# Half-width products in one block per pair, and softmax denominators from sums that GpSimd makes

## The chip, the core and the metric

The kernel runs on one core of a Trainium2 chip. The metric is the device time of one execution in microseconds, the median of several. Its engines work in parallel, each through its own instructions in order: TensorE (PE), VectorE (DVE), ScalarE (ACT), GpSimd (POOL) and SyncE (SP, which starts transfers).

## The reference

Input x is 16 sequences of 512 tokens of 256 numbers. After a layer norm, two branches are computed from the same rows, and the output is x plus both.

- Attention: another layer norm, latents c_q and c_kv of 128 each, then 16 heads of 64 for q, k and v, with rotary turns of q and k; softmax(q·k/8) times v in each head, and an output projection with a residual.
- Experts: 8192 tokens are scored against 8 centroids, and each expert in turn takes its 1024 best remaining tokens; each token then goes through its expert's two-layer network with gelu.

```
scores = einsum('bhqd,bhkd->bhqk', q, k) * scale
attn   = softmax(scores)
out    = einsum('bhqk,bhkd->bhqd', attn, v)
```

All of it is float32. The kernel writes a float32 product as three products of rounded parts (high times high, high times remainder, remainder times high; type fp32r), or as one product of plain float32 operands, which the trace shows as two instructions.

## The kernel before

Four stages follow each other: constants, layer norm and scores, attention (with the routing of the experts spread over it), and the expert networks. The change touches attention alone, `attention_stage`.

Attention works sequence by sequence (16), in each over 8 pairs of heads. `each_pair` runs a loop of seven rounds, each of an even and an odd sequence, and then sequences 14 and 15 written out. g counts the pairs over all sequences (128), p those within one. Each engine has its own `body`, in which the order of work is written out by hand, and counting semaphores join them.

A pair goes through these steps. Two pairs ahead, TensorE makes four projections (`project`, L466: qA, qB, kA, kB), all through one PSUM tile, `xb`; VectorE turns each into `rot` (`rotate`, L861), and GpSimd adds the halves into qr (`sum_q`, L986) and kr (`sum_k`, L993). One pair ahead, ScalarE rounds qr and kr (`rounded`, L650, and `rounded_k`, L664: two casts for qC, one for kA, for each of the two heads, then two for kB), GpSimd makes the remainder of q for head 0 (`q_rest`, L979), VectorE that of q for head 1 (L855) and those of k (`k_rest`, L850). TensorE then multiplies q by k in four blocks of rows (`maxima`, L491) into the PSUM tile `mb`, VectorE takes each block's row maxima (`reduce`, L859) before the next block may start, a transposition (`maxima_rows`, L496) and `row_maxima` (L873) turn them into operand rows, and TensorE computes transposed scores in four blocks kt (`scores`, L508 and L509) in a ring of two PSUM slots, less the maxima. ScalarE takes the exponential of each into `probs` (`exps`, L675), one of two buffers by the pair's parity.

From `probs` come two things, both with 64 columns of the array for each head (half-width products): the product with v (`times_v`, L519, four blocks of 4 instructions) into `po`, and the column sums, as a product with ones (`denominators`, L529, 16 instructions) into `xb`. VectorE transposes the sums (`den_rows`, L881), takes reciprocals (L885) and spreads them (L887), and multiplies (`normalise`, L894) into oT.

Before the change these two lag by one pair: in TensorE's pair p stand `times_v` 0 and 1 of pair p-1, scores 0 and 1, the denominators of p-1, maxima 0, qA, `times_v` 2, maxima 1, qB, scores 2, maxima 2, kA, `times_v` 3, maxima 3, scores 3, kB and `maxima_rows`. At the end of a sequence TensorE waits for the row maxima of the pair to come, makes six of eight output projections (`out_pair`, L544), then the last pair's `times_v` and denominators, then the other two; then the values of the next sequence (`values`, through L431 to L433), which ScalarE copies (L685) before it rounds. Pairs 4 and 5 also carry the next sequence's transposed rows and latents, with a remainder each from GpSimd (`rest`, L974).

Routing rides along in the first seven rounds: in 13 of the 16 pairs of a round VectorE counts (`route_first`), GpSimd sums the counts over the partitions (`sum_partitions`, L1000, a `partition_all_reduce`), and VectorE uses the sum (`route_second`). That is 91 pairs of 128; the other 37 have no such sum. GpSimd's order in a pair is `q_rest` for the pair to come, `sum_partitions`, `sum_q`, `sum_k`, then `rest` in pairs 4 and 5; in the last two sequences it ends with some indirect transfers (L1007). `q_rest` waits for the first kA cast of ScalarE, which waits for the `sum_k` of the pair before.

## Time and profile before

| | |
|---|---|
| median of 3 runs | 3528.72 us (3524.98 to 3530.72) |
| profiled execution, its own time | 3519.53 us |
| its span | 3517.5 us |
| TensorE busy (matmul) | 3150.4 us, 90% |
| VectorE busy | 2330.2 us, 66% |
| ScalarE busy | 1471.8 us, 42% |
| GpSimd busy | 977.2 us, 28% |
| mean granted clock of TensorE | 0.968 of full |

Attention takes the stretch from about 140 to 3050 us of it. Busy time leaves out instructions that set up an engine, so an engine can be taken without being busy here; the idle time before a group, and what ended it ("issue" where nothing seen did), tells of that.

### The profile page before, as it was taken

How to read it: one execution, taken by the hardware profiler on the slowest of the kernel's cores; microseconds unless marked ns; L12 is line 12 of the kernel's file. 1: busy time of each engine (PE TensorE's matmuls, PEld its weight loads, DVE VectorE, ACT ScalarE, POOL GpSimd, SP SyncE). 2: the span in 40 equal slices, each digit the busy share in tenths (PEclk: the TensorE clock that was granted, in tenths of full speed). 3: DMA queues.
4: the chain of work that ended last, by engine and by line, in shares of the span. 5: the costliest groups of instructions: out<-in, count | busy, mean ns of one | idle time of the engine just before them, and what ended most of it. 6: DMA issues, size and time to landing. Idle time of an engine off the chain costs nothing. (4 is left out here: it accounts for less than half of the span.)

```text
span 3517.5 us, 42077 instructions
## 1 busy us (share of the span) xinstructions
PE 3150.4 (90%) x13308; PEld 1782.4 (51%) x13308; DVE 2330.2 (66%) x3435; ACT 1471.8 (42%) x1959; POOL 977.2 (28%) x780
## 2 busy tenths in 40 slices
PE   4589998999999989999999899999999999698888
PEld 1244544454545444545454545454545454387777
DVE  4468585858575858585858576858585747366655
ACT  3444453535344535453535353535344444132222
POOL 2222221212131212221312131312221434354543
PEclk8689999999999999999999999999999999899999
DMA  6300000000000000000000000000000000323231
GB/s 221 131 1 7 13 7 13 7 13 7 13 7 13 7 13 7 13 7 13 7 13 7 13 7 13 7 13 7 13 7 12 7 13 1 93 81 104 79 105 37
DMA packets 77835, 100.94 MB, mean 29 GB/s; under 512 B 16688, under 2 KB 60592, under 8 KB 77360
## 3 DMA queue, kind: packets, MB, share of 16 engines
q1 hardware_dynamic: 67248, 72.97, 6.3%
q0 software_dynamic: 10368, 25.21, 2.2%
q8 instruction: 117, 1.92, 0.2%
q14 instruction: 102, 0.84, 0.1%
HBM read 64.57 MB, written 33.59 MB: 28 GB/s over the span
## 5 line engine op out<-in xcount | busy, mean ns | idle before, releaser
L675 ACT ACTIVATE at_probs<-at_ring 128x1024 f32<-128x1024 f32 x512 | 523.8, 1023 | 725.8 <-PE at_ring L509 722.7
L859 DVE TENSOR_REDUCE at_mx<-at_maxima 128x2 f32<-128x1024 f32 x512 | 621.0, 1213 | 47.0 <-PE at_maxima L491 34.2
L519 PE MATMUL at_out<-at_probs,at_V 128*64 128x512 f32 x2048 | 520.6, 610 | 11.3 <-DVE at_oT L894 11.3
L491 PE MATMUL at_maxima<-at_kA,at_qC 128*128 128x512 f32 x1024 | 379.6, 452 | 103.9 <-DVE at_kA L850 61.2
L529 PE MATMUL at_mixed<-at_probs,ones 128*64 128x512 f32 x2048 | 466.9, 598 | 0.0
L850 DVE TENSOR_TENSOR at_kA<-at_kr,at_kA 64x512 fp32r<-64x512 f32 x256 | 206.5, 806 | 335.4 <-ACT at_kA L662 325.2
L508 PE MATMUL at_ring<-at_qC,at_kA 128*128 128x512 f32 x1024 | 421.9, 412 | 1.4 <-ACT at_V L685 0.3
L986 POOL TENSOR_TENSOR at_qr<-at_rot 128x512 f32<-128x512 f32 x128 | 162.6, 1271 | 922.0 <-issue 604.4
L509 PE MATMUL at_ring<-at_qD,at_kB 72*128 72x512 f32 x1024 | 407.9, 398 | 0.0
L491 PEld LDWEIGHTS at_maxima<-at_kA,at_qC 128*128 128x128 f32 x1024 | 157.2, 191 | 453.6 <-DVE at_mx L859 226.5
L979 POOL TENSOR_TENSOR at_qD<-at_qr,at_qC 64x512 fp32r<-64x512 f32 x128 | 210.3, 1643 | 511.8 <-ACT at_kA L662 511.6
L881 DVE STREAM_TRANSPOSE at_den_t<-at_mixed 128x512 f32<-128x512 f32 x128 | 91.8, 717 | 386.1 <-PE at_mixed L529 384.0
L658 ACT CAST at_qC<-at_qr 64x512 fp32r<-64x512 f32 x256 | 158.0, 617 | 341.1 <-POOL at_qr L986 334.9
L529 PEld LDWEIGHTS at_mixed<-at_probs,ones 128*64 128x64 f32 x2048 | 137.1, 136 | 269.1 <-issue 269.1
L508 PEld LDWEIGHTS at_ring<-at_qC,at_kA 128*128 128x128 f32 x1024 | 194.8, 190 | 146.0 <-DVE at_qD L873 64.2
L544 PE MATMUL at_maxima<-at_wo,at_oT 128*128 128x256 f32 x1024 | 240.1, 394 | 30.2 <-DVE at_qD L873 30.2
L1240 PE MATMUL ff_ps_o<-ff_w,ff_hh 128*128 128x256 f32 x1536 | 210.5, 288 | 43.4 <-DVE ff_hh L1318 43.4
L685 ACT COPY at_V<-at_ring 128x1024 f32<-128x1024 f32 x64 | 64.9, 1015 | 430.6 <-PE at_ring L433 430.6
L544 PEld LDWEIGHTS at_maxima<-at_wo,at_oT 128*128 128x128 f32 x1024 | 196.6, 196 | 79.3 <-DVE at_qD L873 35.4
L1240 PEld LDWEIGHTS ff_ps_o<-ff_w,ff_hh 128*128 128x128 f32 x1536 | 201.9, 192 | 59.3 <-DVE ff_hh L1318 51.4
L519 PEld LDWEIGHTS at_out<-at_probs,at_V 128*64 128x64 f32 x2048 | 115.7, 135 | 222.1 <-issue 178.3
L509 PEld LDWEIGHTS at_ring<-at_qD,at_kB 72*128 72x128 f32 x1024 | 195.4, 191 | 39.4
(162 smaller groups left out, 4829.1 us busy)
## 6 DMA issues: line engine op xcount, KB each, us to landing
rows_scratch<-ln_zb SPq DMA_DIRECT2D x16, 1024.0 KB, 8.5
at_zr<-rows_scratch SPq DMA_DIRECT2D x32, 512.0 KB, 3.4
ff_raw<-in_w SPq DMA_DIRECT2D x16, 1024.0 KB, 8.2
ln_x<-in_x SPq DMA_DIRECT2D x16, 512.0 KB, 3.9
rows_scratch<-at_zr SPq DMA_DIRECT2D x16, 512.0 KB, 3.0
raw_wq<-in_wq SPq DMA_DIRECT2D x1, 1024.0 KB
raw_wk<-in_wk SPq DMA_DIRECT2D x1, 1024.0 KB
at_wo<-in_woT SPq DMA_DIRECT2D x1, 1024.0 KB
```

The source lines that it names most:

```text
L491: last = T.matmul(mb[:, i], qC[:, par, head, q * P:(q + 1) * P], kA[:, par, head], start=True, stop=True)
L508: T.matmul(slot[:, head], kA[:, par, head, keys], qC[:, par, head], start=True, stop=False)
L509: last = T.matmul(slot[:, head], kB[0:DH + MROWS, par, head, keys], qD[0:DH + MROWS, par, head], start=False, stop=True)
L519: last = T.matmul(po[head * DH:(head + 1) * DH], V[:, kt, h * DH:(h + 1) * DH], probs[:, p % 2, kt, head], start=(kt == 0), stop=(kt == TQ ...
L529: last = T.matmul(xb[head * DH:(head + 1) * DH], t["ones"][:, 0:DH], probs[:, p % 2, kt, head], start=(kt == 0), stop=(kt == TQ - 1))
L544: last = T.matmul(mb[:, q // 2, (q % 2) * D:(q % 2 + 1) * D], oT[:, p, q * P:(q + 1) * P], wo[:, p], start=(p == 0 and q % 2 == 0), stop=( ...
L675: A.activation(probs[:, p % 2, kt], ring[ring_local(b, "S", p, kt) % 2][:], ACT.Exp, scale=SCALE).then_inc(ring_read, 1)
L850: V_.tensor_tensor(kA[o, par, head], kr[s], kA[s, par, head].bitcast(F32), ALU.subtract).then_inc(alo_ready, 1)
L859: V_.tensor_reduce(mx[:, 2 * j:2 * j + 2], mb[:], AX.X, ALU.max, negate=True).then_inc(m_read, 1)
L979: G.tensor_tensor(qD[0:DH, p % 2, 0], qr[0:DH], qC[0:DH, p % 2, 0].bitcast(F32), ALU.subtract).then_inc(qlo_ready, 1)
L986: G.tensor_tensor(qr[:], rot[:, 0], rot[:, 1], ALU.add).then_inc(qr_ready, 1)
L1240: last = T.matmul(acc(q), xx, ww, start=(f == 0 and m == 0 and q % 2 == 0), stop=(f == NF - 1 and m == 2), skip_group_check=True)
```

## The change

The denominators no longer take the four blocks of `probs`: GpSimd adds blocks 0 and 1 into `halves[:, 0]` and blocks 2 and 3 into `halves[:, 1]`, each an addition of 128 partitions by 1024, and TensorE multiplies the two sums with ones, 8 instructions for 16. On GpSimd the first addition stands after `sum_partitions`, the second between `sum_q` and `sum_k`.

All half-width products of a pair stand in one block at the end of its own pair: `times_v` 0, 1 and 2, the denominators, `times_v` 3. Scores 2 and 3 move ahead of qB and kA. ScalarE rounds everything for the pair to come before the four exponentials; VectorE makes both remainders of k and its remainder of q at the start of the pair, and normalises after `reduce(1)`. At the end of a sequence the output projections of all eight pairs follow the last block. `den_t` shares the buffer of `rec`, and `posi` that of `ge`, which makes room for `halves`.

```diff
@@ -292,9 +292,10 @@
         qD = sb("qD", [P, 2, 2, S], R)
         mx = sb("mx", [P, MROWS])
         probs = sb("probs", [P, 2, TQ, 2, S])
-        den_t = sb("den_t", [P, S])
+        halves = sb("halves", [P, 2, 2, S])
         rec_col = sb("rec_col", [P, S // 32])
         rec = sb("rec", [P, S])
+        den_t = rec
         oT = sb("oT", [P, PAIRS, S])
 
         v = sb("rt_v", [P, NT])
@@ -311,7 +312,7 @@
         one = sb("rt_one", [P, 8])
         nrem = sb("rt_nrem", [P, 2])
         pos = sb("rt_pos", [P, NT])
-        posi = sb("rt_posi", [P, NT], I32)
+        posi = ge[:, 0].bitcast(I32)
         ring = [c.enter_context(nc.psum_tensor(f"at_ring{i}", [P, 2, S], F32)) for i in range(2)]
         mb = c.enter_context(nc.psum_tensor("at_maxima", [P, 2, S], F32))
         po = c.enter_context(nc.psum_tensor("at_out", [P, S], F32))
@@ -328,6 +329,7 @@
         hi_ready, kb_ready = sem("hi_ready"), sem("kb_ready")
         alo_ready, qlo_ready = sem("alo_ready"), sem("qlo_ready")
         rec_step = sem("rec_step")
+        halves_added = sem("halves_added")
         h32_ready, hhi_ready, hlo_ready = sem("h32_ready"), sem("hhi_ready"), sem("hlo_ready")
         c32_ready, chi_ready, clo_ready = sem("c32_ready"), sem("chi_ready"), sem("clo_ready")
         z_loaded, res_loaded, res_stored, reload = sem("z_loaded"), sem("res_loaded"), sem("res_stored"), sem("reload")
@@ -358,10 +360,10 @@
 
             order = []
             for p in range(PAIRS):
-                order += [("den", p - 1)] if p else []
                 order += [(w, p + 2) for w in ("qA", "qB", "kA", "kB")] if p + 2 < PAIRS or kind != "odd_last" else []
                 order += [("list", j) for j in range(2) if LIST_AT.get((kind, j)) == p]
-            return order + [("den", PAIRS - 1)]
+                order += [("den", p)]
+            return order
 
 
 
@@ -521,13 +523,13 @@
                 if kt == TQ - 1:
                     last.then_inc(pv_full, 1)
 
-            def denominators(b, xs, p):
+            def denominators(b, xs, g, p):
                 pe.wait_ge(x_read, x_at(xs, ("den", p)))
-                pe.wait_ge(ring_read, ring_at(b, "S", p, TQ - 1) + 1)
-                for kt in range(TQ):
+                for half in range(2):
+                    pe.wait_ge(halves_added, 2 * g + half + 1)
                     for head in range(2):
-                        last = T.matmul(xb[head * DH:(head + 1) * DH], t["ones"][:, 0:DH], probs[:, p % 2, kt, head],
-                                        start=(kt == 0), stop=(kt == TQ - 1))
+                        last = T.matmul(xb[head * DH:(head + 1) * DH], t["ones"][:, 0:DH], halves[:, half, head],
+                                        start=(half == 0), stop=(half == 1))
                 last.then_inc(x_full, 1)
 
             def earlier(xs, e, j):
@@ -552,7 +554,6 @@
                 values(b)
                 for p in range(PAIRS):
                     g = PAIRS * b + p
-                    prev = (b, g - 1, p - 1)
                     ahead = not last or p + 2 < PAIRS
                     nxt = not last or p + 1 < PAIRS
 
@@ -564,26 +565,17 @@
                         if nxt:
                             maxima(g + 1, p + 1, j, b)
 
-                    if p:
-                        times_v(*prev, 0)
-                        times_v(*prev, 1)
                     scores(b, g, p, 0)
                     scores(b, g, p, 1)
-                    if p:
-                        denominators(b, xs, p - 1)
                     mxs(0)
                     proj("qA")
-                    if p:
-                        times_v(*prev, 2)
                     mxs(1)
+                    scores(b, g, p, 2)
                     proj("qB")
-                    scores(b, g, p, 2)
                     mxs(2)
+                    scores(b, g, p, 3)
                     proj("kA")
-                    if p:
-                        times_v(*prev, 3)
                     mxs(3)
-                    scores(b, g, p, 3)
                     proj("kB")
                     if nxt:
                         maxima_rows(g + 1)
@@ -594,16 +586,14 @@
                     for j in range(2):
                         if LIST_AT.get((xs[1], j)) == p:
                             earlier(xs, i, j)
+                    for kt in range(TQ - 1):
+                        times_v(b, g, p, kt)
+                    denominators(b, xs, g, p)
+                    times_v(b, g, p, TQ - 1)
 
                 g = PAIRS * b + PAIRS - 1
                 pe.wait_ge(m_rows, g + 1 if last else g + 2)
-                for p in range(PAIRS - 2):
-                    out_pair(b, p)
-                for kt in range(TQ - 1):
-                    times_v(b, g, PAIRS - 1, kt)
-                denominators(b, xs, PAIRS - 1)
-                times_v(b, g, PAIRS - 1, TQ - 1)
-                for p in (PAIRS - 2, PAIRS - 1):
+                for p in range(PAIRS):
                     out_pair(b, p)
 
             pe.wait_ge(start, 1)
@@ -689,12 +679,10 @@
                     done = ring_at(b, "V") if p == 0 else ring_at(b, "S", p - 1, TQ - 1) + 1
                     if nxt:
                         rounded(g + 1, p + 1, 0, done)
+                        rounded(g + 1, p + 1, 1, None)
+                        rounded_k(p + 1)
                     exps(b, g, p, 0)
-                    if nxt:
-                        rounded(g + 1, p + 1, 1, None)
                     exps(b, g, p, 1)
-                    if nxt:
-                        rounded_k(p + 1)
                     exps(b, g, p, 2)
                     exps(b, g, p, 3)
                     if p == 4 and not last:
@@ -878,6 +866,7 @@
                 dve.wait_ge(x_full, x_at(xs, ("den", p)) + 1)
 
 
+                dve.wait_ge(o_done, g + O0)
                 V_.transpose(den_t[:], xb[:]).then_inc(x_read, 1)
 
             def reciprocals(xs, g, p):
@@ -912,23 +901,21 @@
                     route_first(i, xs, last_two, PAIRS * odd + p)
                     if nxt:
                         k_rest(g + 1, p + 1, 0)
+                        k_rest(g + 1, p + 1, 1)
+                        q_rest(g + 1, p + 1)
                     if p:
                         den_rows(xs, g - 1, p - 1)
                     red(0)
-                    if nxt:
-                        k_rest(g + 1, p + 1, 1)
                     turn("qA")
                     if p:
                         reciprocals(xs, g - 1, p - 1)
                     red(1)
+                    if p:
+                        normalise(b, last, g - 1, p - 1)
                     turn("qB")
-                    if nxt:
-                        q_rest(g + 1, p + 1)
                     red(2)
                     turn("kA")
                     red(3)
-                    if p:
-                        normalise(b, last, g - 1, p - 1)
                     turn("kB")
                     if nxt:
                         row_maxima(g + 1, p + 1)
@@ -992,6 +979,14 @@
                     pool.wait_ge(kb_ready, g)
                 G.tensor_tensor(kr[:], rot[:, 2], rot[:, 3], ALU.add).then_inc(kr_ready, 1)
 
+            def add_half(b, xs, g, p, half):
+
+                pool.wait_ge(ring_read, ring_at(b, "S", p, 2 * half + 1) + 1)
+                if half == 0 and not (isinstance(g, int) and g == 0):
+                    pool.wait_ge(x_full, (x_at(xs, ("den", p - 1)) if p else xs[0] - 1) + 1)
+                G.tensor_tensor(halves[:, half], probs[:, p % 2, 2 * half], probs[:, p % 2, 2 * half + 1],
+                                ALU.add).then_inc(halves_added, 1)
+
             def sum_partitions(e, j):
 
                 width = CANDS if 1 <= j <= ROUNDS else 1
@@ -1018,8 +1013,10 @@
                         q_rest(g + 1, p + 1)
                     if not last_two and PAIRS * odd + p < SUMS:
                         sum_partitions(i, PAIRS * odd + p)
+                    add_half(b, xs, g, p, 0)
                     if ahead:
                         sum_q(x_at(xs, ("qB", p + 2)), g + 2)
+                    add_half(b, xs, g, p, 1)
                     if ahead:
                         sum_k(x_at(xs, ("kB", p + 2)), g + 2)
                     if p == 4 and not last:
```

## Rows read from the trace of the kernel before

**Rows 1.** Page, part 2: TensorE busy and its granted clock in tenths, slices of 88 us.

```profile
PE   4589998999999989999999899999999999698888
...
PEclk8689999999999999999999999999999999899999
```

**Rows 2.** TensorE's timeline, one pair without a routing sum (start us, length us, engine, line, operation).

```profile
866.70 0.27 PE L496 MATMUL at_maxima<-ident,at_mx 128*8 128x128 f32 x1
867.14 1.94 PE L519 MATMUL at_out<-at_probs,at_V 128*64 128x512 f32 x8 [0.17 <-DVE at_oT L894]
869.01 0.50 PE L508 MATMUL at_ring<-at_qC,at_kA 128*128 128x512 f32 x1
869.35 0.40 PE L509 MATMUL at_ring<-at_qD,at_kB 72*128 72x512 f32 x1
...
871.07 3.65 PE L529 MATMUL at_mixed<-at_probs,ones 128*64 128x512 f32 x16
...
884.86 0.27 PE L496 MATMUL at_maxima<-ident,at_mx 128*8 128x128 f32 x1
```

**Rows 3.** VectorE's timeline of the same pair.

```profile
866.41 0.68 DVE L894 TENSOR_TENSOR at_oT<-at_out,at_rec 128x512 f32<-128x512 f32 x1
...
875.42 1.23 DVE L859 TENSOR_REDUCE at_mx<-at_maxima 128x2 f32<-128x1024 f32 x1
876.68 0.69 DVE L850 TENSOR_TENSOR at_kA<-at_kr,at_kA 64x512 fp32r<-64x512 f32 x1
...
880.73 0.69 DVE L855 TENSOR_TENSOR at_qD<-at_qr,at_qC 64x512 fp32r<-64x512 f32 x1
```

**Rows 4.** GpSimd's timeline: a pair with a routing sum, then the three that follow.

```profile
811.81 1.27 POOL L993 TENSOR_TENSOR at_kr<-at_rot 128x512 f32<-128x512 f32 x1
813.83 1.77 POOL L979 TENSOR_TENSOR at_qD<-at_qr,at_qC 64x512 fp32r<-64x512 f32 x1 [0.75 <-ACT at_kA L662]
821.39 0.40 POOL L1000 PARTITION_ALL_REDUCE at_rt_tot<-at_rt_cnt  x1 [5.79 <-DVE at_qD L855]
828.58 1.28 POOL L986 TENSOR_TENSOR at_qr<-at_rot 128x512 f32<-128x512 f32 x1 [6.79 <-issue]
...
833.40 1.26 POOL L979 TENSOR_TENSOR at_qD<-at_qr,at_qC 64x512 fp32r<-64x512 f32 x1
...
853.29 1.27 POOL L979 TENSOR_TENSOR at_qD<-at_qr,at_qC 64x512 fp32r<-64x512 f32 x1
...
869.77 1.78 POOL L979 TENSOR_TENSOR at_qD<-at_qr,at_qC 64x512 fp32r<-64x512 f32 x1 [0.73 <-ACT at_kA L662]
```

**Rows 5.** GpSimd's groups by line (count | busy us, mean ns | idle us before).

```profile
L979 POOL TENSOR_TENSOR at_qD<-at_qr,at_qC 64x512 fp32r<-64x512 f32 x128 | 210.3, 1643 | 511.8 <-ACT at_kA L662 511.6
...
L1000 POOL PARTITION_ALL_REDUCE at_rt_tot<-at_rt_cnt x91 | 45.7, 502 | 536.5 <-DVE at_qD L855 267.3 <-DVE at_rot L867 150.8 <-issue 118.3
...
L974 POOL TENSOR_TENSOR at_cl<-at_h,at_cl 128x1024 fp32r<-128x1024 f32 x16 | 37.9, 2370 | 31.8 <-ACT at_cl L648 31.8
```

**Rows 6.** GpSimd's waits, 211.6 to 2707 us (us in total, times, longest us).

```profile
POOL at_qr L986 <- issue: 604.4, 86, 7.8
```

**Rows 7.** Timelines of TensorE and GpSimd across the end of a sequence.

```profile
350.82 10.63 PE L544 MATMUL at_maxima<-at_wo,at_oT 128*128 128x256 f32 x48 [2.01 <-DVE at_qD L873]
...
368.40 3.87 PE L544 MATMUL at_maxima<-at_wo,at_oT 128*128 128x256 f32 x16
371.92 0.58 PE L431 MATMUL at_ring<-at_wv,at_cl 128*128 128x512 f32 x1
...
380.90 1.79 POOL L979 TENSOR_TENSOR at_qD<-at_qr,at_qC 64x512 fp32r<-64x512 f32 x1 [26.78 <-ACT at_kA L662]
```

**Rows 8.** VectorE's timeline, a k remainder while GpSimd works.

```profile
1013.38 2.17 DVE L850 TENSOR_TENSOR at_kA<-at_kr,at_kA 64x512 fp32r<-64x512 f32 x1 [2.83 <-ACT at_kA L662]
```

**Rows 9.** GpSimd's timeline, first sum for q in sequences 0 and 14.

```profile
219.30 1.27 POOL L986 TENSOR_TENSOR at_qr<-at_rot 128x512 f32<-128x512 f32 x1 [7.22 <-issue]
...
2713.47 1.28 POOL L986 TENSOR_TENSOR at_qr<-at_rot 128x512 f32<-128x512 f32 x1 [5.73 <-DVE at_qD L855]
```

## Prediction before the run

> **What bounds it now.** I read the page first: in attention TensorE is busy nine tenths or more of nearly every slice, at nearly full clock [rows 1]. So fewer products look like less time. Then I read one pair's timeline, to see whether TensorE's own work sets its length. A pair without a routing sum takes 18.16 us from one `maxima_rows` to the next [rows 2]. It has two parts. First TensorE works alone: `times_v` 0 and 1, scores 0 and 1, denominators, maxima 0, up to the first reduction at 875.42 [rows 3]: 8.72 us. Then VectorE works nearly without a gap from there to the next `maxima_rows`: four reductions, each waited for by the next maxima, and what stands between them: 9.44 us. TensorE's other products hide beside that. The reader is to see that a pair is a loop through two engines, and that only what stands in its part counts.
>
> Third, GpSimd, which the page calls 28% busy. Its timeline says otherwise [rows 4]: a routing sum is recorded with 0.40 us, but it starts 5.79 us after the operation before it ended, and the next one starts 6.79 us after it, put down to "issue". Over all 91 sums the wait before is 536.5/91 = 5.90 us and the sum 0.50 us [rows 5]; the wait behind is 604.4/86 = 7.03 us, 7.8 at most [rows 6]. Where a pair has no such sum, `sum_q` is released by VectorE's remainder instead. I take it that GpSimd changes its program before the sum and back behind it, and is taken for 5.90 + 0.50 + 7.03 = 13.43 us in 91 of 128 pairs.
>
> GpSimd's operations also form a ring from pair to pair: `sum_k` releases ScalarE's cast of kA, the cast releases `q_rest`, and the sum, `sum_q` and `sum_k` follow in order. Before the change that ring is 1.64 + 13.43 + 1.28 + 1.27 + 0.75 = 18.4 us [rows 4, 5]: as long as the pair. There is nothing to spare on GpSimd in a routing pair.
>
> **The change, pair without a routing sum.** The denominators lose 8 of 16 instructions of 3.65/16 = 0.23 us [rows 2], 1.8 us. But TensorE's own part doesn't shrink by that: `times_v` 2 and 3 (8 instructions), so far hidden beside the reductions, move into it. It has 32 instructions before and after. What goes is two of four changes between full and half width, 0.34 instead of 0.23 us at the first product behind one (869.01 to 869.35 [rows 2]), so 0.2 us, and the 0.17 us in which `times_v` 0 waited for `normalise` [rows 2]: 8.72 becomes 8.35. VectorE's part loses a remainder of k and one of q (0.69 each) and takes in `normalise` (0.68) [rows 3]: 9.44 becomes 8.74. Sum 17.1, 1.1 us less. Three remainders of 0.69 us and the den transposition now stand in TensorE's part, 8.35 us long: hidden as long as ScalarE's casts come; if not, qA is late next, since `xb` is held until `den_rows`. ScalarE's casts before the exponentials cost nothing: scores 2 and 3 wait for them, and TensorE's half-width block covers them. The second addition (2.37 us, the 128 by 1024 subtraction [rows 5]) follows the last exponential. Between scores 3 and the product that needs it stand 8 full-width products and 16 half-width ones, 24 x 0.23 = 5.5 us at least, which leaves 3.1 us for the exponential and the handovers: hidden.
>
> At the end of a sequence the block covers TensorE's wait of 2.01 us for the row maxima [rows 7], and the denominators save 1.8: 3.8 us. Sequences 14 and 15 have no routing sum: 14 x 1.1 + 2 x 3.8 = 23 us less. Their indirect transfers stay behind `sum_k`; GpSimd has slack there.
>
> **The change, pair with a routing sum.** Two additions of 2.37 us join the ring, since the second stands ahead of `sum_k`: 18.4 + 4.74 = 23.11 us, against 17.1 for the loop of TensorE and VectorE. So GpSimd sets these pairs. Nothing hides the additions: behind them wait `sum_q` and `sum_k`, behind those ScalarE's casts, `q_rest` and the next sum, and on TensorE the second half of the denominators, with `times_v` 3, the next scores and all that follows.
>
> A price that no row shows as it will be is that of VectorE and GpSimd in each other's way. A k remainder took 2.17 instead of 0.69 us while GpSimd worked [rows 3, 8], and `q_rest` 1.77 instead of 1.26 us when VectorE was there first [rows 4]. On the ring only the delay of GpSimd counts: at least nothing (GpSimd first), at most about 0.5 us for each of four operations, 2.0. VectorE's large two-input operations besides the remainders number one a pair, so I take 0.2: a routing pair takes 23.3 us. The Trainium skill (SBUF — State Buffer, Who interferes with whom) states that a VectorE instruction with two SBUF inputs and a GpSimd one that reads SBUF exclude each other for the whole instruction; by it alone, with 0.69 us of VectorE ahead of each of four operations, the pair would be 2.8 longer and the sum 250 us higher. The trace agrees that they exclude each other, but not that it happens each time.
>
> **The sum.** A round of two sequences, from one `sum_q` to the same one a round later, takes (2713.47 - 219.30)/7 = 356.3 us now [rows 9]. After:
> - even sequence, 8 routing pairs, to the end of its last addition: 8 x 23.3, plus the two `rest` of 2.37, less the stretch from `sum_k` to `q_rest` (811.81 to 813.83 [rows 4], 2.02): 189.1;
> - odd sequence: 5 x 23.3 + 2.37, then two pairs without a sum (833.40 to 869.77 [rows 4], 36.4, less 2.2) and a last one of 17.1 - 2.02: 168.2;
> - from the last addition to the next `q_rest`: 4 instructions of denominators, 4 of `times_v`, two changes of width 2.1; 64 output products at 3.52/16 each, 14.1; values, copies and casts from 371.92 to 380.90, 9.0 [rows 7]: 25.2, twice, 50.3.
>
> Together 407.6, which is 51.3 more, times seven 359 us. 3519.5 + 359 - 23 = 3855 us, against the profiled execution's own 3519.5. The median of the runs is 9 us above it, so 3864.
>
> **Rivals.**
> - *The wait around a routing sum is not GpSimd's time*, and the additions fit into it. For it speaks the page: 28% busy, and the first wait often put down to VectorE. Then every pair goes by the loop of 17.1: 13 x 6.2 us less in a round, 327; 3519.5 - 205 - 23, and 9: 3300 us. It decides once a routing pair is under 19.6 us, that is, with a sum under 9.7 us. Against it: the wait behind averages 7.03 us with a longest of 7.8, and nothing seen ends it in 86 of 91 places [rows 6].
> - *TensorE's clock falls.* It will be idle a quarter of a routing pair or more. The second slice of the page has it half busy at 0.6 of its clock [rows 1], a mix of 1.2 and 2.4 GHz. At 1.2 GHz throughout, TensorE's own part of 8.35 us doubles, with that of VectorE some 25.5 us or, where products between the reductions show too, 27.5: 4.2 us more in 91 pairs, at most 4250; I take half of it, 4060. Against it: such pairs still hold 60 instructions of 0.23 us, 14 us, and a slower TensorE is also busier; 6 us of slack take up much. The Trainium skill (TensorE: Matmul & The Clock Gate, Part 1) says that an idle array is put to 1.2 GHz; the low clock in the half-busy slice agrees.
> - *VectorE becomes the bound*, as four operations (both k remainders, one for q, the comparison of routing) each wait out an addition of 2.37 us: 9.5 us against 6.2 of slack, 3.3 more a pair, 4160 us. Against it: only the comparison meets the additions in time.
>
> **Chances and range.** Forecast 0.70, no GpSimd bound 0.13, lower clock 0.12, VectorE 0.05. A change under 0.2%, 7 us, can't be told from none here. Within the forecast a routing pair lies between 22.3 us (`q_rest` 1.26, sum 5.79 + 0.40 + 6.79 [rows 4], nothing in the way) and 24.5 (another 1.2 of the 2.0 above): 3773 to 3973. The range goes on to 4030 for part of the clock case and down to 3750. Faster 0.13, within 0.2% 0.01 (only a routing pair of 19.6 gives that), slower 0.86.
>
> **What would show it.** Right: GpSimd's timeline in routing pairs without a gap but the 0.75 us, `sum_q` to `sum_q` near 23.3 us; TensorE's denominators waiting for `halves`; pairs of the last two sequences near 17.1 us; the clock still above 0.9 in them. Wrong: routing pairs under 20 us, an addition over 3 us, a wait behind the sum that shrinks, or a granted clock near 0.6 in routing pairs. If the last sequences don't come under 18.2, the loop of two engines was misread.

## The result and the profile after

The changed kernel took 3863.54 us (median of 4 runs, 3862.96 to 3864.93) against 3529.12 (3524.98 to 3530.72) for the kernel before in the same comparison: 1.095 of it, 95% interval 1.0931 to 1.0969. It is slower by 334 us; the forecast was 3864. The profiled execution took 3863.91 us, its span is 3861.8, and the mean granted clock fell from 0.968 to 0.900.

Parts 1 and 2 of its page, which answer to [rows 1], and two groups of part 5, which answer to [rows 5] (L987 is the new addition, L995 the routing sum):

```profile
PE 3075.4 (80%) x12284; PEld 1812.5 (47%) x12284; DVE 2516.8 (65%) x3435; ACT 1462.0 (38%) x1959; POOL 1577.9 (41%) x1036
...
PE   4577888777878787878777887778777999868898
...
PEclk8688899988998898889888889889898999989999
...
L987 POOL TENSOR_TENSOR at_halves<-at_probs 128x1024 f32<-128x1024 f32 x256 | 607.0, 2371 | 745.8 <-issue 560.8
...
L995 POOL PARTITION_ALL_REDUCE at_rt_tot<-at_rt_cnt x91 | 43.1, 474 | 539.1 <-issue 414.3
```

TensorE has dropped from nine tenths to seven or eight. GpSimd, which now sets the pace, is called 41% busy: its two program changes are not busy time. They stand as idle time before L995 (539.1/91 = 5.92 us each; 5.90 before [rows 5]) and before L987, the operation behind the sum now. GpSimd's timeline of a pair with a routing sum, to be held against [rows 4]:

```profile
616.79 1.79 POOL L966 TENSOR_TENSOR at_qD<-at_qr,at_qC 64x512 fp32r<-64x512 f32 x1 [26.41 <-ACT at_kA L652]
624.33 0.40 POOL L995 PARTITION_ALL_REDUCE at_rt_tot<-at_rt_cnt  x1 [5.75 <-issue]
632.08 2.33 POOL L987 TENSOR_TENSOR at_halves<-at_probs 128x1024 f32<-128x1024 f32 x1 [7.34 <-issue]
634.38 1.26 POOL L973 TENSOR_TENSOR at_qr<-at_rot 128x512 f32<-128x512 f32 x1
635.60 2.33 POOL L987 TENSOR_TENSOR at_halves<-at_probs 128x1024 f32<-128x1024 f32 x1
637.90 1.25 POOL L980 TENSOR_TENSOR at_kr<-at_rot 128x512 f32<-128x512 f32 x1
639.88 1.26 POOL L966 TENSOR_TENSOR at_qD<-at_qr,at_qC 64x512 fp32r<-64x512 f32 x1 [0.73 <-ACT at_kA L652]
```

From `q_rest` to `q_rest` it takes 23.09 us, without a gap but ScalarE's 0.73 and the two changes of 5.75 and 7.34. Here is what TensorE does at the end of that stretch (timeline), and two of the waits between 220 and 2900 us (us in total, times, longest):

```profile
634.46 1.08 PE L531 MATMUL at_mixed<-at_halves,ones 128*64 128x512 f32 x4 [2.37 <-POOL at_halves L987]
...
637.99 1.98 PE L531 MATMUL at_mixed<-at_halves,ones 128*64 128x512 f32 x4 [2.45 <-POOL at_halves L987]
```

```profile
POOL at_halves L987 <- issue: 539.4, 76, 7.7
...
PE at_mixed L531 <- POOL at_halves L987: 339.4, 165, 3.1
```

The half-width block is held up twice, once for each of GpSimd's sums of two tiles. Between 220 and 2900 us that is 339.4 us of waiting in which TensorE has nothing else to do, since scores, maxima and projections come behind the block in its program. GpSimd's wait behind the sum is 539.4/76 = 7.10 us; it was 7.03 [rows 6]. It has not shrunk, so the additions did not fit into it.

The round, from GpSimd's timeline, as [rows 9]:

```profile
223.37 1.26 POOL L973 TENSOR_TENSOR at_qr<-at_rot 128x512 f32<-128x512 f32 x1
...
3081.58 1.28 POOL L973 TENSOR_TENSOR at_qr<-at_rot 128x512 f32<-128x512 f32 x1 [1.99 <-DVE at_rot L855]
```

(3081.58 - 223.37)/7 = 408.3 us against 356.3. The spans differ by 3861.8 - 3517.5 = 344.3 us: 4.1 before the first of these rows, 364.0 in the seven rounds, 23.8 less behind the last.

A pair of the last two sequences, without a routing sum, from one `maxima_rows` (L498) to the next, on TensorE, and VectorE's first reduction in it; these answer to [rows 2] and [rows 3]:

```profile
3246.99 0.27 PE L498 MATMUL at_maxima<-ident,at_mx 128*8 128x128 f32 x1 [0.17 <-DVE at_mx L847]
3247.20 2.79 PE L521 MATMUL at_out<-at_probs,at_V 128*64 128x512 f32 x12
3249.82 1.89 PE L531 MATMUL at_mixed<-at_halves,ones 128*64 128x512 f32 x8
3251.54 1.03 PE L521 MATMUL at_out<-at_probs,at_V 128*64 128x512 f32 x4
3252.50 0.50 PE L510 MATMUL at_ring<-at_qC,at_kA 128*128 128x512 f32 x1
...
3263.53 0.27 PE L498 MATMUL at_maxima<-ident,at_mx 128*8 128x128 f32 x1 [0.27 <-DVE at_mx L847]
```

```profile
3255.13 1.22 DVE L847 TENSOR_REDUCE at_mx<-at_maxima 128x2 f32<-128x1024 f32 x1 [1.51 <-PE at_maxima L493]
```

The block is in one piece, without a wait, and the pair takes 16.54 us instead of 18.16. There the change does what it is for.

### The profile page after: what moved, and what is told of

The parts are those of the page before. It is cut to its first block and busy times, and to the rows that moved or that the text cites. A ratio compares the mean times of both kernels' runs of the same rounds, so it can differ in the third digit from the quotient of the medians.

```text
span 3861.8 us, 40779 instructions
## 1 busy us (share of the span) xinstructions
PE 3075.4 (80%) x12284; PEld 1812.5 (47%) x12284; DVE 2516.8 (65%) x3435; ACT 1462.0 (38%) x1959; POOL 1577.9 (41%) x1036
## 5 line engine op out<-in xcount | busy, mean ns | idle before, releaser
L987 POOL TENSOR_TENSOR at_halves<-at_probs 128x1024 f32<-128x1024 f32 x256 | 607.0, 2371 | 745.8 <-issue 560.8
L531 PE MATMUL at_mixed<-at_halves,ones 128*64 128x512 f32 x1024 | 349.0, 777 | 354.0 <-POOL at_halves L987 354.0
L521 PE MATMUL at_out<-at_probs,at_V 128*64 128x512 f32 x2048 | 559.5, 671 | 0.0
L510 PE MATMUL at_ring<-at_qC,at_kA 128*128 128x512 f32 x1024 | 448.7, 438 | 0.7 <-ACT at_V L675 0.3
L511 PE MATMUL at_ring<-at_qD,at_kB 72*128 72x512 f32 x1024 | 426.1, 416 | 0.0
L966 POOL TENSOR_TENSOR at_qD<-at_qr,at_qC 64x512 fp32r<-64x512 f32 x128 | 206.2, 1611 | 452.4 <-ACT at_kA L652 452.1
L531 PEld LDWEIGHTS at_mixed<-at_halves,ones 128*64 128x64 f32 x1024 | 67.8, 157 | 566.6 <-POOL at_halves L987 343.5
L510 PEld LDWEIGHTS at_ring<-at_qC,at_kA 128*128 128x128 f32 x1024 | 211.7, 207 | 204.0 <-issue 152.5
L521 PEld LDWEIGHTS at_out<-at_probs,at_V 128*64 128x64 f32 x2048 | 150.6, 151 | 288.0 <-issue 270.5
L995 POOL PARTITION_ALL_REDUCE at_rt_tot<-at_rt_cnt x91 | 43.1, 474 | 539.1 <-issue 414.3
L652 ACT CAST at_kA<-at_kr 64x512 fp32r<-64x512 f32 x256 | 157.8, 616 | 249.9 <-POOL at_kr L980 248.1
```

The source lines that it names most:

```text
L510: T.matmul(slot[:, head], kA[:, par, head, keys], qC[:, par, head], start=True, stop=False)
L511: last = T.matmul(slot[:, head], kB[0:DH + MROWS, par, head, keys], qD[0:DH + MROWS, par, head], start=False, stop=True)
L521: last = T.matmul(po[head * DH:(head + 1) * DH], V[:, kt, h * DH:(h + 1) * DH], probs[:, p % 2, kt, head], start=(kt == 0), stop=(kt == TQ ...
L531: last = T.matmul(xb[head * DH:(head + 1) * DH], t["ones"][:, 0:DH], halves[:, half, head], start=(half == 0), stop=(half == 1))
L966: G.tensor_tensor(qD[0:DH, p % 2, 0], qr[0:DH], qC[0:DH, p % 2, 0].bitcast(F32), ALU.subtract).then_inc(qlo_ready, 1)
L987: G.tensor_tensor(halves[:, half], probs[:, p % 2, 2 * half], probs[:, p % 2, 2 * half + 1], ALU.add).then_inc(halves_added, 1)
```

## The experiments

The theory: GpSimd's ring sets the routing pairs, because a routing sum costs it 13.4 us and the two additions 4.7 on top. The rivals: those 13.4 us are something else's time; the clock; VectorE. Each experiment is a diff against the changed kernel unless another is named; e1 to e4 ran beside one set of runs of the kernel before (3529.20 us), e5 to e8 beside another (3523.11), e9 and e10 beside a third (3520.72). e6, e7, e9 and e10 do spare work that nothing reads; e4, e5 and e8 compute the routing sums by another engine; none leaves work out.

### e1: the new order alone

The denominators are made from the four probability tiles again, 16 products; GpSimd makes no additions.

```diff
-                for half in range(2):
-                    pe.wait_ge(halves_added, 2 * g + half + 1)
+                pe.wait_ge(ring_read, ring_at(b, "S", p, TQ - 1) + 1)
+                for kt in range(TQ):
...
-                    add_half(b, xs, g, p, 0)
...
-                    add_half(b, xs, g, p, 1)
```

> The new order of work on all engines, but the denominators again from the four blocks of probabilities (16 instructions), and no additions on GpSimd. Theory (GpSimd's ring sets routing pairs of the changed kernel): the ring is 18.4 us again, the loop of TensorE and VectorE 16.55 + 8 x 0.23 = 18.4 us; 3500 to 3540 us, as before. Rival (the order of work, or its effect on TensorE's clock, costs the time): routing pairs stay over 21 us, 3700 us or more.

3573.77 us (3568.91 to 3590.16), 1.0141 of the kernel before (1.011 to 1.0172): the additions are by far the most of the loss (290 of 334 us), but the order costs 45 us, which neither the theory (3500 to 3540) nor the rival (3700 or more) had. Pairs without a sum take 18.27 us, where they took 18.16, so the new order alone gives them nothing: the 1.7 us that they win in the changed kernel are the eight products fewer (8 x 0.22). Whether the additions would have won the same in the old order was not run. From `q_rest` to `q_rest`, the routing pairs without a `rest` take 18.7 to 20.5 us, median 19.7, where the kernel before has 18.0 to 19.4, median 18.5. GpSimd's timeline, and VectorE's row for the second half of the rotated q:

```profile
770.26 1.78 POOL L966 TENSOR_TENSOR at_qD<-at_qr,at_qC 64x512 fp32r<-64x512 f32 x1 [0.75 <-ACT at_kA L652]
777.91 0.49 POOL L995 PARTITION_ALL_REDUCE at_rt_tot<-at_rt_cnt  x1 [5.87 <-issue]
786.48 1.26 POOL L973 TENSOR_TENSOR at_qr<-at_rot 128x512 f32<-128x512 f32 x1 [8.08 <-issue]
...
789.73 1.79 POOL L966 TENSOR_TENSOR at_qD<-at_qr,at_qC 64x512 fp32r<-64x512 f32 x1 [0.75 <-ACT at_kA L652]
```

```profile
778.41 0.67 DVE L855 TENSOR_TENSOR at_rot<-at_mixed,at_sin 128x512 f32<-128x512 f32 x1
```

The start of GpSimd's program change, in the view of line 973 between 777 and 788 us:

```profile
L973 POOLq MODIFY_POOL_CONFIG  x2: 11/11/11, 779.3 to 779.3; - x2
```

The wait behind the sum is 8.08 us, not 7.0; over all 91 sums it averages 8.25, where it was 7.07. The sum ended at 778.40; the half that `sum_q` reads was ready at 779.08; `sum_q` started 7.40 us after that, and the change stands at 779.3, not at the sum's end. This gave a new theory: GpSimd turns back to its other program only when its next operation may start, so what that operation waits for is paid ahead of the 7 us, not inside them. e9 tests it.

### e2: one addition

The first sum of two tiles stays; tiles 2 and 3 go to TensorE as they are, 12 products.

```diff
-                for half in range(2):
-                    pe.wait_ge(halves_added, 2 * g + half + 1)
+                pe.wait_ge(halves_added, g + 1)
...
+                for kt in (2, 3):
...
-                    add_half(b, xs, g, p, 1)
```

> GpSimd adds blocks 0 and 1 only; blocks 2 and 3 go through the product with ones directly (12 instructions in all). Theory: a routing pair loses exactly one addition of 2.37 us, 23.2 to 20.8; other pairs and the ends of the sequences gain 4 x 0.23 us; 3864 - 91 x 2.37 + about 40 = 3690 us. Rival (contention of VectorE and GpSimd, or a clock that falls with waiting): not in proportion; 3600 or less where the first addition did little harm, 3750 or more where one is enough.

3667.12 us (3663.63 to 3675.29), 1.0391 (1.0373 to 1.0408). Routing pairs without a `rest` take 20.9 us in the median, for instance 21.17 from `q_rest` at 647.96 to 669.13. So from none to one to two additions: 3574, 3667, 3864. In the medians of the routing pair the steps are 1.2 us (19.7 to 20.9) and 2.3 us (20.9 to 23.2), not 2.37 each: the first addition stands where e1 waited for `sum_q`'s input, and takes up that wait, which is 1.03 us on average.

### e3: the additions behind `sum_k`

In routing pairs both additions are issued behind `sum_k`, so that nothing of the chain through ScalarE's casts waits for them.

```diff
-                    add_half(b, xs, g, p, 0)
+                    late = not last_two and PAIRS * odd + p < SUMS
+                    if not late:
+                        add_half(b, xs, g, p, 0)
...
+                    if late:
+                        add_half(b, xs, g, p, 0)
+                        add_half(b, xs, g, p, 1)
```

> In routing pairs both additions stand behind the sum for k instead of ahead of it. Theory (the ring is GpSimd's own time, whatever its order): only the 0.75 us goes in which it waited for the cast of kA, since that now runs beside an addition; 22.4 us a routing pair, 3864 - 68 = 3796 us. Rival (what costs is that k and its casts come late): both come 4.7 us earlier and the pairs fall towards 19 us, 3480 to 3600 us.

4167.04 us (4156.28 to 4174.14), 1.1817 (1.1795 to 1.184). Neither the theory (3796) nor the rival (3480 to 3600) had this. Routing pairs without a `rest` take 23.5 to 27.4 us, median 26.5. GpSimd's timeline, its program change as the trace dates it (group of one line, 712 to 726 us), VectorE's row for the second half of q, and TensorE's denominators:

```profile
705.40 1.71 POOL L966 TENSOR_TENSOR at_qD<-at_qr,at_qC 64x512 fp32r<-64x512 f32 x1
712.97 0.49 POOL L995 PARTITION_ALL_REDUCE at_rt_tot<-at_rt_cnt  x1 [5.86 <-issue]
724.52 1.25 POOL L973 TENSOR_TENSOR at_qr<-at_rot 128x512 f32<-128x512 f32 x1 [11.06 <-issue]
...
726.96 5.09 POOL L987 TENSOR_TENSOR at_halves<-at_probs 128x1024 f32<-128x1024 f32 x2
732.01 1.72 POOL L966 TENSOR_TENSOR at_qD<-at_qr,at_qC 64x512 fp32r<-64x512 f32 x1
```

```profile
L973 POOLq MODIFY_POOL_CONFIG  x2: 11/11/11, 717.4 to 717.4; - x2
```

```profile
716.50 0.67 DVE L855 TENSOR_TENSOR at_rot<-at_mixed,at_sin 128x512 f32<-128x512 f32 x1
```

```profile
729.44 1.97 PE L531 MATMUL at_mixed<-at_halves,ones 128*64 128x512 f32 x4 [6.04 <-POOL at_halves L987]
...
732.11 1.98 PE L531 MATMUL at_mixed<-at_halves,ones 128*64 128x512 f32 x4 [0.70 <-POOL at_halves L987]
```

The sum ended at 713.46. The program change stands at 717.4, right behind the end of the rotated half at 717.17, and `sum_q` starts 7.1 us later: the change back is again held until the next operation's input is there, here for 3.7 us. And the additions are not free behind `sum_k`: TensorE's denominators wait 6.04 us for them, and behind those come the scores, the maxima and, 11.7 us after the last addition of a pair, the rotated q of the next. Ring: 11.7 + 7.35 + `sum_q`, `sum_k` and the additions 7.6 = 26.6 us. Moving an operation off one cycle put it on a longer one. On that longer ring stands TensorE, so here its clock counts too: behind the wait of 6.04 us, eight half-width products take 3.61 us (732.11 to 735.72), where twelve of them take 2.79 at 747.55. That is some 2 of the 11.7 us.

### e4: the routing sums on TensorE

The counts times a tile of ones give the sum over partitions in every partition; VectorE copies it out of PSUM. GpSimd keeps the additions and has no sum any more. This is the changed kernel's order with the 13.4 us taken away.

```diff
+            def routing_sum(xs, e, k, p):
+                width = CANDS if 1 <= k <= ROUNDS else 1
+                pe.wait_ge(x_read, x_at(xs, ("sum", p)))
+                pe.wait_ge(rt_count, SUMS * e + k + 1)
+                T.matmul(xb[:, 0:width], t["ones"][:], cnt[:, 0:width], start=True, stop=True).then_inc(x_full, 1)
...
+                        if kt == 0 and not last_two and PAIRS * odd + p < SUMS:
+                            routing_sum(xs, i, PAIRS * odd + p, p)
...
+                dve.wait_ge(x_full, n + 1)
+                V_.tensor_copy(tot[:, 0:width], xb[:, 0:width]).then_inc(x_read, 1)
...
-                    if not last_two and PAIRS * odd + p < SUMS:
-                        sum_partitions(i, PAIRS * odd + p)
```

> The changed kernel with the 91 routing sums made by TensorE: a product of the counts with ones behind the first product with v, and a copy by VectorE. GpSimd keeps both additions. Theory (a routing sum takes 13.4 us of GpSimd): its work in a pair falls from 22.5 to 9 us, and the loop of TensorE and VectorE, 16.6 us and up to 1 us for the sum, the copy and VectorE's waits for additions, sets every pair; 3864 - 91 x 5.8 = 3336 us. Rival (those waits aren't GpSimd's time, and the additions cost by themselves): over 3700 us.

3340.42 us (3337.06 to 3342.74), 0.9465 of the kernel before (0.9449 to 0.948), 523 us below the changed kernel. GpSimd's timeline of a pair of the kind that took 23.09 us:

```profile
721.33 1.26 POOL L984 TENSOR_TENSOR at_qD<-at_qr,at_qC 64x512 fp32r<-64x512 f32 x1 [0.73 <-ACT at_kA L662]
727.82 2.38 POOL L1005 TENSOR_TENSOR at_halves<-at_probs 128x1024 f32<-128x1024 f32 x1 [5.22 <-PE at_mixed L436]
732.48 1.29 POOL L991 TENSOR_TENSOR at_qr<-at_rot 128x512 f32<-128x512 f32 x1 [2.29 <-DVE at_rot L873]
733.98 2.37 POOL L1005 TENSOR_TENSOR at_halves<-at_probs 128x1024 f32<-128x1024 f32 x1 [0.21 <-ACT at_probs L675]
...
738.30 1.26 POOL L984 TENSOR_TENSOR at_qD<-at_qr,at_qC 64x512 fp32r<-64x512 f32 x1 [0.73 <-ACT at_kA L662]
```

16.97 us, and the same additions now wait for ScalarE's exponentials (the first is put down to TensorE, but the second exponential ended at 727.66). The additions alone are not too much for GpSimd; together with the sums they are. What the sums cost elsewhere: two TensorE rows of 0.26 us and a copy of 0.17 us.

### e5: the same in the kernel before

The edit of e4, made in the kernel before, with TensorE's sum at the end of the pair.

```diff
+                    if not last_two and PAIRS * odd + p < SUMS:
+                        routing_sum(xs, i, PAIRS * odd + p, p)
```

> The kernel before with the 91 routing sums made by TensorE at the end of the pair, nothing else. GpSimd is then free for 13 us of such a pair. Theory (in the kernel before GpSimd's ring of 18.4 us and the loop of TensorE and VectorE of 18.2 us were equally long): little is won, a routing pair goes from about 18.6 to 18.2 us, and TensorE's wait for VectorE's last turn ahead of the sum gives up to 1 us back; 3480 to 3560 us. Rival (GpSimd alone held routing pairs back): 3440 us or less.

3555.17 us (3546.97 to 3555.79), 1.0091 (1.0067 to 1.0115). So the gain of e4 is neither the one part nor the other. Without GpSimd's sums the old order gets no faster, for its pair is set by the loop of TensorE and VectorE (19.17 us with the added sum in it, 18.17 without one), which was as long as the ring: two bounds at one length. The run does not measure the missing sums alone: where TensorE's sum stands, it first waits 0.84 us for VectorE's last turn, and so it lengthens the loop by 1.0 us. With that given back in 91 pairs it would be 3464 us, an estimate, 59 below its own runs of the kernel before and still far above e4. In these runs only the additions and the missing sums together shorten both.

### e6: a second sum behind the first

```diff
+                G.partition_all_reduce(one[:, 7:8], cnt[:, 0:1], P, RADD)
```

> The changed kernel with a second sum over the partitions (of one count, into a spare column) right ahead of each routing sum, so that the program of GpSimd is changed as often as before and the summing is done twice. Theory (the 13.4 us are two changes of program, in and back out): the second sum adds 0.5 to 2 us to 91 pairs, 3910 to 4050 us. Rival (each sum takes 13.4 us by itself): 5080 us.

3888.37 us (3885.67 to 3894.91), 1.1047 (1.1021 to 1.1073): 25 us more than the changed kernel, or 31 when each is set against its own runs of the kernel before, so 0.27 to 0.34 us for each of 91 spare sums, less than the 0.5 expected at least, and far from 13.4. GpSimd's timeline:

```profile
648.86 0.40 POOL L995 PARTITION_ALL_REDUCE at_rt_one<-at_rt_cnt  x1 [5.85 <-issue]
649.18 0.56 POOL L996 PARTITION_ALL_REDUCE at_rt_tot<-at_rt_cnt  x1
657.19 2.33 POOL L987 TENSOR_TENSOR at_halves<-at_probs 128x1024 f32<-128x1024 f32 x1 [7.45 <-issue]
```

A second sum follows with no gap, 0.32 us behind the start of the first. The price is for the change between kinds of operation, 5.9 us there and 7.1 to 7.5 back, not for the sum. The Trainium skill (GPSIMD Engine Reference, 2.1 Instruction dispatch) states a load of about 6 us, with no instruction of its own in the profile, at the first call of a freshly loaded kernel; the trace agrees in size, with 5.9 us ahead of each of the 91 sums and not of the first alone, and it shows a second and longer wait on the way back.

### e7: filler products against the clock

```diff
+                for n in range(FILL if routing else 0):
+                    T.matmul(xb[:], wq[:, 0, 0, 0:P], wv[:, 0, 0:S], start=True, stop=True)
```

Ten products stand ahead of the denominators in routing pairs, where TensorE waits anyway.

> The changed kernel with ten full-width products of constant operands in each routing pair, written to the tile of the denominators before these, where TensorE waits some 2.4 us for the first addition. They keep TensorE busy and its clock up. Theory (GpSimd sets these pairs): 3864 us within 10, with a mean clock over 0.92. Rival (the lower clock costs part of the time): 3800 us or less.

3857.70 us (3856.78 to 3859.20), 1.0958 (1.0935 to 1.098), and the granted clock is 0.935 instead of 0.900. TensorE's timeline: the ten fill the first wait, the second stays.

```profile
650.84 2.58 PE L531 MATMUL at_mixed<-at_wv,at_wq 128*128 128x512 f32 x10
653.36 1.08 PE L535 MATMUL at_mixed<-at_halves,ones 128*64 128x512 f32 x4
656.63 1.98 PE L535 MATMUL at_mixed<-at_halves,ones 128*64 128x512 f32 x4 [2.20 <-POOL at_halves L991]
```

That is 6 us less than the changed kernel, and nothing when each is set against its own runs of the kernel before (334.6 and 334.4 us above them). The lower clock is real, and the half of its fall that the fillers take back (0.968 before, 0.900, 0.935) was worth 6 us at most. The other half was not tested; it falls on an engine with slack, since in the routing pair shown above GpSimd has no gap in which it waits for TensorE.

### e8: `normalise` earlier, on top of e4

```diff
+                        reciprocals(xs, g - 1, p - 1)
+                        normalise(b, last, g - 1, p - 1)
...
-                    if p:
-                        reciprocals(xs, g - 1, p - 1)
...
-                    if p:
-                        normalise(b, last, g - 1, p - 1)
```

Both go ahead of the pair's first reduction, into time in which VectorE waits.

> The kernel with the routing sums on TensorE, and VectorE's reciprocals and normalisation right behind the transposition of the denominators, ahead of the first reduction, where VectorE waited 1.5 us for the first maxima. Theory (a pair is now TensorE's part plus VectorE's from the first reduction to the transposed maxima): 1.5 us of VectorE's work leave its part, 16.5 to 17.0 us a pair fall by 0.8 to 1.5; 3340 - 128 x 1.0 = 3210 us. Rival (TensorE's products between the maxima are long enough to hold it up by themselves): within 20 us of 3340.

3480.22 us (3478.93 to 3484.20), 0.9889 (0.9868 to 0.991): 140 us worse than e4, which had 0.9465, and neither what the theory (3210) nor what the rival (within 20 of 3340) had. Most pairs of the last two sequences shrink as meant, 16.53 to 15.94 us. In routing pairs VectorE has no such time: after the routing step it comes late. Its timeline, and TensorE's beside it:

```profile
770.37 1.71 DVE L758 TENSOR_TENSOR at_rt_ge<-at_rt_v,at_rt_cand 128x448 f32<-128x448 f32 x1
...
776.77 0.69 DVE L901 TENSOR_TENSOR at_oT<-at_out,at_rec 128x512 f32<-128x512 f32 x1
777.38 1.21 DVE L865 TENSOR_REDUCE at_mx<-at_maxima 128x2 f32<-128x1024 f32 x1
```

```profile
775.43 0.62 PE L494 MATMUL at_maxima<-at_kA,at_qC 128*128 128x512 f32 x2
...
778.64 0.73 PE L494 MATMUL at_maxima<-at_kA,at_qC 128*128 128x512 f32 x2 [1.89 <-DVE at_mx L865]
```

Such a pair takes 17.56 us instead of 17.0. Added up over the seven rounds against e4, the routing pairs within a sequence take 65 us more, those with a `rest` 43, and the 14 pairs behind the last sum of a round 35. Many of these last 19 to 25 us; in the one from 851.17 to 872.16 TensorE's products are 0.63 us long from 861.28 to 865.97, and the granted clock is 0.83 from 850 to 870 us. A wait and the lower clock seem to feed each other there; that was seen, not shown, and why these pairs and not others stays open.

### e9 and e10: a small operation behind the sum

An addition of one column of constants stands right behind each routing sum, so that GpSimd's next operation waits for nothing. e9 is e1 with it, e10 the kernel before with it.

```diff
+                G.tensor_tensor(one[:, 7:8], t["ident"][:, 0:1], t["ident"][:, 1:2], ALU.add)
```

> The kernel with the new order and no additions, and right behind each routing sum a one-column addition of constants on GpSimd that waits for nothing. In the kernel without it, sum_q came 7.4 us after VectorE's turn of qB had ended. Theory (GpSimd changes its program back only once the next operation that needs it may start, so that sum_q paid for the change after its own wait): the small addition starts the change at once, beside that wait, and a routing pair falls from 19.5 us towards the 18.3 of the others; 3574 - 91 x 1.1 = 3474 us. Rival (the change back starts right behind the sum anyway, and sum_q waits for something else): unchanged or 10 us slower, 3574 to 3590 us.

> The kernel before with the same small addition behind each routing sum. Its routing pairs take about 18.6 us, with 18.4 for GpSimd's ring if the change back is never late, and 18.2 for the other loop. Theory: at most 0.4 us of 91 pairs is won, less the small addition; 3490 to 3535 us. Rival (it has no such waiting): 3530 to 3550 us.

e9: 3495.69 us (3491.66 to 3500.18), 0.9929 (0.9909 to 0.9949): 25 us below its own runs of the kernel before, where e1 was 45 above its own. Its GpSimd timeline, and the start of the change back in the view of line 996 between 741 and 750 us:

```profile
741.88 0.49 POOL L995 PARTITION_ALL_REDUCE at_rt_tot<-at_rt_cnt  x1 [5.97 <-issue]
749.28 0.18 POOL L996 TENSOR_TENSOR at_rt_one<-ident 128x1 f32<-128x1 f32 x1 [6.92 <-issue]
749.43 1.26 POOL L973 TENSOR_TENSOR at_qr<-at_rot 128x512 f32<-128x512 f32 x1
```

```profile
L996 POOLq MODIFY_POOL_CONFIG  x2: 83/83/83, 742.3 to 742.4; - x2
```

The wait is 6.92 us again, where it was 8.08, and (25 + 45)/91 = 0.77 us for each sum. The traces date the change back itself. Over all 91 sums it stands 1.03 us behind the sum's end on average in e1 and 3.27 in e3, and within 0.1 us of that end at every sum in e9 and in the changed kernel; from it to the next operation it takes 7.0 to 7.2 us on average in each of them. The theory of the held change back stands. e10: 3526.83 us (3519.15 to 3531.66), 1.0017 (1.0005 to 1.0028), 6 us more and no gain: in the old order that input was there by the end of the sum (0.02 us late on average). So the 45 us of e1 were this wait, and without it the order brings 25 us. These come at the ends of the sequences: over the seven rounds of e9 the 14 steps across an end are 38 us shorter than before (in both kernels from `q_rest` to `q_rest`), and the pairs themselves 12 us longer.

## Why the prediction was right, and where not

**What sets the pair.** Right, and shown from both sides. GpSimd's timeline is full (23.09 us), the denominators wait for the halves, leaving one addition to TensorE takes 196 us away, moving the sums off GpSimd 523. That 28% busy hid a full engine was the step on which the sign hung.

**13.43 us around a routing sum.** Right as a cost: 5.92 + 0.47 + 7.10 = 13.49 measured. e6 shows that it is two program changes. But the prediction took the 7.03 behind the sum as a fixed time that starts at the sum's end. It starts when the next operation may start (e1, e3, e9). In the changed kernel this did no harm, since the next operation there is the first addition, whose tiles are ready.

**The ring, 23.3 us.** Right: routing pairs lie between 22.6 and 24.0, median 23.2, those with a `rest` between 24.3 and 25.4, median 24.8, so a `rest` adds 1.6 us and not the 2.37 of the working. The 0.2 us for GpSimd and VectorE in each other's way fits too, but they collide more than that shows. It is VectorE that waits: the routing comparison averages 1389 ns (L740; 710 in the kernel before), and a two-input operation of 64 columns behind an addition 2.31 us (L733, at 632.18). GpSimd's additions stay at 2371 ns, 2.76 us at most; of its operations `q_rest` is held up, by no more than before (1611 ns on average, 1643 before). By the rule of the Trainium skill (SBUF — State Buffer, Who interferes with whom), with GpSimd behind VectorE four times a pair, the pair would have been 2.8 us longer; the trace agrees that the two exclude each other, but at the additions with GpSimd first. So VectorE as the bound came no nearer: what it waits, it has in slack.

**A pair without a sum, 17.1 us.** Direction right, and the term mis-sized: 16.54 measured, 1.6 us less than before instead of 1.1. TensorE's part is 8.14 (not 8.35), for the 24 products of the block, from 3247.20 to 3252.50, take 0.221 us each, where I had priced 0.23. VectorE's is 8.40 (not 8.74), and 0.29 us of that lie at the pair's end: from the third turn to the transposition it is 1.98 us (3261.55 to 3263.53), where it was 2.27 (882.59 to 884.86). Before the change `times_v` 3 and scores 3 stood there in TensorE's order, which the working had as hidden; that they are the reason is likely and was not tested.

**The round.** 408.3 against 407.6, but made of misses that cancel. From the first to the last `q_rest` of an even sequence (616.79 to 781.41) it is 164.6 us, where the working gives 167.8. In the odd one the step over the two pairs behind the last sum is 37.1 instead of 34.2 (947.16 to 984.28), and across its end 42.2 instead of 40.3. These two pairs took 36.4 before, so they won nothing: the 1.1 us each were read from a pair without routing work, and here VectorE still ends a round of routing (964.54 to 970.40). The five routing pairs (118.8) and the end of the even one (46.9) were right within 0.4.

**The last two sequences.** 23 us less forecast. From the last `sum_q` row above to the end of the span it is 23.8, so this term held, by luck in part: the pairs gave more than forecast (14 x 1.6 = 22.4 us, not 15.4) and the rest of the stretch less (1.4, not 7.6).

**The sum.** The terms gave 359 - 23 = 336 us more; the spans differ by 344.3. Of the miss 4.1 us are ahead of the first round, 5 in the seven rounds. I also added 9 us for the median above the profiled execution; after the change there is no such distance (3863.54 and 3863.91). These two misses cancel, so the working was good to about 9 us and no better than that.

**The clock.** The sign asked for above 0.9 "in them", which can be read of routing pairs or of the last sequences. In routing pairs it was 0.88 from 616 to 782 us and 0.86 from 820 to 900, so there this step failed by its own mark, and the page has the clock in attention at eight and nine tenths where [rows 1] had nine; from 3150 to 3400 us it was 0.95. The reason given against the rival, that slack takes it up, held as far as it was tested: 6 us at most for half of the fall (e7), not 200.

**What wasn't foreseen** was that a new order by itself can cost through GpSimd (e1). I had the order as a gain of TensorE's that the ring only hides in routing pairs, and did not ask what `sum_q` would wait for behind the sum.

## What to carry to other kernels

Read an engine's timeline, not its busy share: an engine at 28% was full in its routing pairs, with gaps of 6 and 7 us put down to nothing or to an engine that had long been done. Before work is moved to such an engine, remove what makes the gaps, and when two bounds have one length, change both at once: moving the sums to TensorE cost 32 us in the old order (e5) and took 523 off the changed kernel (e4). An engine's early or late arrival, not its total slack, decides whether an operation may be moved ahead (e3, e8).

## What the runs showed of the hardware that was not expected

- GpSimd's change back to its ordinary program starts when its next operation's input is there (717.4 us, for an input that ended at 717.17), and the next operation starts 6.7 to 7.9 us after that, 7.0 to 7.2 on average in each of six traces. An operation of 0.18 us that waits for nothing, put behind the sum, starts it early and was worth 70 us where that input came late (e9 against e1), and nothing where it did not (e10).
- A second partition sum in a row costs some 0.3 us, where the first costs 13.4.
- VectorE's smallest two-input operations wait out GpSimd's additions: the one of one column (L751) averages 767 ns where it was 159, while the additions themselves are not lengthened.
